# Where VectorE ends the MLP's norm in the local-attention layers of a fused four-block kernel

## The edit

In VectorE's table, the last part of the MLP's norm (`norm_out`: three small steps of the reciprocal root, four operations that write the normed rows, and the addition of the bias b2 to z) goes from part 2 of step 8 to part 0 of the same step. There it stands ahead of VectorE's copy of turned probabilities and of the first reciprocal of the sums of that step. In TensorE's table, the turn of the normed rows (`turn_h`) goes from part 0 of step 9 to part 2 of step 8, ahead of the turn of probabilities that opens step 9. Nothing else changes.

```diff
@@ LocalLayers.pe
         def between(s, part):
-            self.run(s, part, ((7, 0, project_out), (-5, 2, turn_z), (7, 2, shift_rows), (-4, 2, lambda i: project_qk(i, 1)), (9, 0, turn_h),
+            self.run(s, part, ((7, 0, project_out), (-5, 2, turn_z), (7, 2, shift_rows), (-4, 2, lambda i: project_qk(i, 1)), (8, 2, turn_h),
                                (9, 1, hidden), (10, 0, project_mlp), (-4, 0, lambda i: project_qk(i, 0)),
@@ LocalLayers.dve
         def between(s, part):
-            self.run(s, part, ((-5, 2, columns), (7, 0, add_output), (-1, 0, lambda i: copy_k(i, 1)), (7, 2, norm_in), (-4, 0, lambda i: times_cos(i, 0)), (8, 2, norm_out),
+            self.run(s, part, ((-5, 2, columns), (7, 0, add_output), (-1, 0, lambda i: copy_k(i, 1)), (7, 2, norm_in), (-4, 0, lambda i: times_cos(i, 0)), (8, 0, norm_out),
                                (-4, 2, lambda i: times_cos(i, 1)),
```

## The program it belongs to

```python
def _layer(x, wqkv, qs, ksc, wo, lg, lb, w1, b1, w2, b2):
    h = shift_token(x)                 # second half of the columns comes from the row before
    q, k, v = jnp.split(h @ wqkv, 3, axis=-1)
    q = l2norm(q) * qs; k = l2norm(k) * ksc        # 8 heads of 64
    q, k = rotary_xpos(q, k)
    o = local_attention(q, k, v)                   # band of 64, softmax
    x = x + o @ wo
    h = shift_token(x)
    mu = h.mean(-1, keepdims=True)
    var = h.var(-1, keepdims=True)
    h = (h - mu) / jnp.sqrt(var + 1e-05) * lg + lb
    a, g = jnp.split(h @ w1 + b1, 2, axis=-1)
    return x + (a * gelu(g)) @ w2 + b2
```

## The kernel as it stood

| what | value |
|---|---|
| time, median of 3 runs | 983.1 us (982.81 to 984.33) |
| the profiled execution | 983.89 us, span 982.1 us |
| TensorE (PE) busy | 881.2 us, 90% of the span |
| VectorE (DVE) busy | 660.1 us, 67% |
| ScalarE (ACT) busy | 572.9 us, 58% |
| GpSimd (POOL) busy | 351.1 us, 36% |
| turns of the norm's rows (`turn_h`) | 16, from 244.5 to 436.7 us |

### Its profile

The page is one execution under the profiler, slowest core; times in us unless marked ns, Lnnn a source line. Parts: engine busy times, 40 slices in busy tenths (PEclk is TensorE's granted clock), DMA queues, the critical chain, the costliest instruction groups (busy, mean ns, idle before and its releaser), DMA issues. The chain is left out here.

```text
span 982.1 us, 20346 instructions
## 1 busy us (share of the span) xinstructions
PE 881.2 (90%) x6439; PEld 665.0 (68%) x6439; DVE 660.1 (67%) x2542; ACT 572.9 (58%) x1603; POOL 351.1 (36%) x517
## 2 busy tenths in 40 slices
PE   6999998877988888899999999999988997889796
PEld 4777775545655556667777777777757984658566
DVE  5566567767889889567577667657743568687732
ACT  4877776664766666656565656656642522372334
POOL 1333336654455543222333243252322720010035
PEclk9999999899998899999999999999987999899988
DMA  9991000000000000000000007000005833000002
GB/s 308 138 209 49 1 2 1 1 23 1 1 1 1 2 1 2 1 1 26 2 2 2 1 12 277 2 13 1 2 12 162 252 89 164 1 1 4 1 24 41
DMA packets 40414, 44.97 MB, mean 46 GB/s; under 512 B 4726, under 2 KB 33964, under 8 KB 39542
## 3 DMA queue, kind: packets, MB, share of 16 engines
q1 hardware_dynamic: 37270, 39.49, 15.1%
q0 software_dynamic: 3040, 4.19, 1.7%
HBM read 34.12 MB, written 10.31 MB: 45 GB/s over the span
## 5 line engine op out<-in xcount | busy, mean ns | idle before, releaser
L321 POOL TENSOR_SCALAR arena<-arena,recip 128x256 f32<-128x256 f32 (+3 forms) x384 | 199.6, 531 | 414.2 <-DVE recip L284 413.6
L256 ACT ACTIVATE arena<-arena,negmax 128x256 f32<-128x256 f32 (+3 forms) x384 | 208.4, 544 | 73.1 <-DVE negmax L301 72.7
L213 PE MATMUL ps<-ident,arena 128*128 128x128 f32 x960 | 153.1, 280 | 10.1 <-POOL arena L321 9.0
L213 PEld LDWEIGHTS ps<-ident,arena 128*128 128x128 f32 x960 | 112.9, 143 | 62.1 <-issue 42.8
L301 DVE CUSTOM_DVE_ANT_0 arena<-ps,kmask_all 128x512 f32<-128x512 f32 x128 | 87.2, 690 | 75.5 <-PE ps L201 74.0
L201 PE MATMUL ps<-arena 64*128 64x256 f32 (+2 forms) x768 | 98.8, 376 | 4.3 <-DVE negmax L301 3.6
L225 PE MATMUL ps<-arena 128*64 128x128 f32 (+1 forms) x1280 | 97.9, 291 | 0.0
L225 PEld LDWEIGHTS ps<-arena 128*64 128x64 f32 x1280 | 70.1, 136 | 30.2 <-issue 24.1
L276 DVE COPY arena<-ps 128x512 f32<-128x512 f32 (+1 forms) x128 | 83.4, 651 | 2.4 <-PE ps L213 2.3
L301 DVE CUSTOM_DVE_ANT_0 arena<-ps,mask 128x256 f32<-128x256 f32 x128 | 48.7, 421 | 49.8 <-PE ps L201 28.3
L265 ACT COPY arena<-ps 128x128 f32<-128x128 f32 (+1 forms) x96 | 28.6, 298 | 85.1 <-PE ps L225 84.8
(11 more groups left out here) (396 smaller groups left out, 1787.9 us busy)
## 6 DMA issues: line engine op xcount, KB each, us to landing
arena<-in_fc SPq DMA_DIRECT2D x23, 256.0 KB, 2.8
slot_table<-blank SPq DMA_DIRECT2D x1, 4716.0 KB, 37.0
experts<-in_fc SPq DMA_DIRECT2D x1, 2304.0 KB, 11.1
experts<-in_proj SPq DMA_DIRECT2D x1, 2304.0 KB, 15.5
experts<-in_inter SPq DMA_DIRECT2D x1, 2048.0 KB, 8.9
experts<-in_output SPq DMA_DIRECT2D x1, 2048.0 KB, 12.5
arena<-in_L_ffn_wqkv SPq DMA_DIRECT2D x2, 768.0 KB
arena<-slot_table SPq DMA_DIRECT2D x23, 65.5 KB, 2.4
```

The costliest lines, as they stand in the source:

```text
L213: last = nc.tensor.transpose(net.ps[:, self.turn_bank + u % 2, dst:dst + P], net.probs[:, u % 4, src:src + P], net.ident[:])
L256: nc.scalar.activation(x, x, ACT.Exp, bias=net.negmax[:, u % 4, i:i + 1], scale=-1.0, accum_out=net.sums[:, u % 4, i:i + 1]).then_inc(self ...
L321: nc.gpsimd.tensor_scalar(x, x, net.recip[:, u % 4, i:i + 1], 1.0, ALU.mult, ALU.mult).then_inc(self.normed, 1)
```

## Forecast, written ahead of the run

The prediction took TensorE's program order, with its idle wait for VectorE's norm, to bound the local layers. Five slots at 2.0 us gave 983.1 - 10.0 = 973.1 us; forecast 973 us, 967 to 979 us for 8 times in 10.

## Timing with the edit

Faster: a run takes 0.94% less time than it did.

The changed kernel takes 973.4 us (median of 4 runs, 971.48 to 975.07), beside 982.95 us for the kernel before in the same job. The ratio is 0.9906, with a 95% interval of 0.9876 to 0.9935: 9.5 us less. The profiled execution took 975.07 us, with a span of 973.3 us.

What follows compares the result with a forecast made beforehand.

Steps and rivals of the forecast that it cites:

- would leave the norm alone: VectorE's norm: with GpSimd idle near 361.7, four operations of about 0.33 us meet nobody; rows ready near 363.2, not 366.3.
- the hidden products would start 2.0 us sooner: TensorE, local layers: the first hidden product, at 367.69 before, starts near 365.7.
- TensorE's wait for the normed rows: Local layers follow TensorE's order; it idles about 3.6 us in each of five slots, 17.9 of 19.6 us.
- GpSimd's lateness would just be taken by its slack: GpSimd is 1.1 us late after the norm; its slack in the next two steps should just take that.
- its rival for a slower kernel: Delayed copy and reciprocal hold both turns of probabilities: five slots lose 1.2 us each, 989 us; slower by over 0.2%: 0.06.
- the sum of 10 us: Local layers: five slots that overlap a later slot's rotation gain 2.0 us each, 10 us less in all.
- the norm's place ahead of the copy and the earlier turn matter: Norm goes ahead of the 0.55 us copy; TensorE's next turn of probabilities needs that copy, 364.1 and no longer 362.3.
- the last three slots bring nothing: No sine work beside the norm there, and two of them wait under 1 us each; counted as nothing.

## Looking back

### Why the prediction was right in its time and wrong in two of its steps

The forecast was 973 us, and the kernel takes 973.4 us, 9.5 us less than before. The main cause is on VectorE. In each of the five local slots that run beside a later slot's rotation, the last part of the norm (three small steps, four row operations, one addition) took 6.65 us of VectorE's time before (360.85 to 367.50) and takes 3.17 us after (353.05 to 356.22), because GpSimd, which waits for the reciprocal behind the norm, no longer runs its 2.3 us add beside it. VectorE's next masks come 3.5 us sooner, ScalarE's gates 3.4 us and the MLP's last products 3.6 us sooner; then TensorE waits 1.18 us for the late GpSimd, and the slot ends 2.0 us sooner. With the reciprocal alone put in front of the norm, so that GpSimd was let go before it, the kernel took 983.4 us: all of the gain was gone. The long norm explains 2.7 of VectorE's 3.5 us there; the other 0.7 us was lost where TensorE's hidden products started late and ran at the low clock, and which of the two cost it was not tried apart.

- That GpSimd, held back by the reciprocal that now stands behind the norm, would leave the norm alone: right. The forecast had the rows written 3.1 us sooner; the norm's turn on TensorE stands 3.27 us sooner in its slot (10.20 us after the slot's first projection before, 6.93 after). A 128x64 row operation fell from up to 2.3 us to 0.31 us. The page "SBUF — State Buffer" of the Trainium skill, in "SBUF: two separate sides", says that VectorE and GpSimd share a pair of ports as an exclusive lock, held for a whole instruction. The traces agree: the long operations end with GpSimd's (in the run with the early reciprocal 364.09 and 364.03 us), and those that read PSUM take 0.33 us in either case.
- That the hidden products would start 2.0 us sooner: right, 2.23 us.
- That the path went through TensorE's wait for the normed rows (3.6 us per slot before), so that these 2.0 us come off the slot: this step failed, though the number fits. With 24 needless transposes in that wait, in the old kernel, TensorE kept its full clock and did the hidden products 1.9 us faster, and the kernel stayed level (981.3 us, ratio 0.9996, 0.9970 to 1.0022; period 30.45 us, 30.44 before): ScalarE's gates started when they did before (16.08 us into the slot, 16.04 before), and TensorE had a new wait of 1.47 us for VectorE. What set the pace was VectorE's order: norm, masks, then ScalarE's exponentials and gates, then VectorE's gated products. In the changed kernel the masks, the gates and the MLP's last products all came 3.4 to 3.6 us sooner, while the hidden products started 2.23 us sooner and ended 4.5 us sooner.
- That GpSimd's lateness would just be taken by its slack: this step failed. The lateness itself was about right: GpSimd's normalisations start 2.54, then 0.87 and 0.87 us later in their slot, and the forecast said 1.1. But TensorE waits for them, 0.86 and 1.18 us at two later turns of probabilities, and its idle time ahead of such turns in the local layers rose from 1.3 to 18.1 us, 12.5 of it for GpSimd. The forecast had this wait only in its rival for a slower kernel, at 1.2 us per slot; the wait came, and the kernel was faster all the same. With one of GpSimd's adds cut to 64 of 1024 columns the kernel took 965.6 us, 1.44 us less per slot. The forecast took the 2.0 us of the hidden products as the slot's gain. What the slot got is VectorE's 3.5 us, which the forecast did not count, less GpSimd's 1.4 us, which it put at nothing; that these leave 2.0 us too is luck, and it is why the sum of 10 us held.
- Not in the forecast at all: the clock. TensorE's granted clock was 0.50 (the 1.2 GHz level) after its 3.6 us idle, and the 12 hidden products took 4.5 to 5.1 us; after, they take 2.8 us at 1.00. This makes most of TensorE's 10.7 us less busy time, and little or none of the gain: the old kernel with the clock kept up stayed level, and with VectorE's part of the change alone one slot at the low clock (4.46 us) had the same period as its neighbours, 28.41 us. That a changed kernel with the low clock in all five slots would be as fast was not tried; with GpSimd's add cut short, where other waits were gone, one such slot took 0.8 us more (27.76 and not 26.98 us).
- That the norm's place ahead of the copy and the earlier turn matter: the forecast gave them a price but not the gain. With the copy back in front of the norm the kernel took 970.0 us, and with the turn in its old place 973.4 us. Neither is needed; the place in front of the reciprocal is.
- That the last three slots bring nothing: right. Measured between hidden products, the three periods that end in them changed by +0.5, -0.4 and +0.1 us.

### What to carry to other kernels

Before pricing a wait on the busiest engine, ask what the work behind it releases, and whether that is waiting for something else too. Here TensorE's products behind the wait were made 1.9 us shorter and the time stayed: the path ran elsewhere, along the in-order work of VectorE. Where GpSimd and VectorE both work from SBUF, the place of the small instruction that lets GpSimd go (here a 0.15 us reciprocal) decides what VectorE's next operations cost; but the engine that is held comes late afterwards, so look for who waits for it in the next two steps. A right sum shows little where two of its terms can be wrong in opposite directions.

### What the runs showed of the hardware

- Several of VectorE's operations with all inputs in SBUF stretched up to the end of GpSimd's instruction, even tiny ones: a 128x2 step took 0.16 us alone and 1.20 us beside the sine products. Not all did: a reduction of 128x1024 took 1.21 us beside a GpSimd add that ran on for 0.86 us after it, and a reciprocal of 128x2 took 0.16 us beside the sine products and 0.15 us with GpSimd idle. An operation of 128x1024 that reads PSUM and a table in SBUF took 1.23 us beside the same GpSimd work and 1.20 us beside a normalisation, so it was not held.
- TensorE's clock fell to the 1.2 GHz level after one idle stretch of 2.71 us in all five slots of the run with the early reciprocal (hidden products 4.3 to 4.5 us). After 1.78 us it fell in one slot of five, with VectorE's part alone. After three short waits of 0.64, 0.71 and 0.33 us it did not fall in the changed kernel's five slots; after the same three waits (0.63, 0.70 and 0.34 us) it fell in one slot of five in the kernel with GpSimd's add cut short, where the granted clock was 0.54 from 322 to 325 us. So the length of the wait alone does not decide it. The page "TensorE: Matmul & The Clock Gate" of the Trainium skill, in "What's actually happening", says that the clock follows how busy TensorE has been of late; the old kernel with 24 needless transposes in the wait agrees: they kept it at 1.00.
